# A GRU recurrence in two halves: VectorE does all four operations of half a before those of half b

**Profiler page.** How to read it: one execution, slowest core, us unless ns; L and a number is a source line. 1 busy time by engine, 2 the same in 40 slices (tenths; PEclk the granted TensorE clock), 3 DMA queues, 4 the chain that set the end, 5 groups by cost and what they waited for, 6 DMA issues and landing times.

```text
span 550.6 us, 18654 instructions; the slowest of 8 cores (547.7 to 550.6 us)
## 1 busy us (share of the span) xinstructions
PE 535.3 (97%) x7716; PEld 468.2 (85%) x7716; DVE 320.7 (58%) x1003; ACT 252.2 (46%) x824; POOL 58.2 (11%) x118
## 2 busy tenths in 40 slices
PE   7979999999989999998999999999999999999997
PEld 7968888888887888887989888888888999998886
DVE  5446666667767766655246676238337677774224
ACT  4635555555554555555434525414434127565210
POOL 0000001110111002100000000000001562000051
PEclk9999999999999999999999999999999989999999
DMA  7951313001533211110052533323231102260002
GB/s 185 306 166 29 110 31 110 4 23 42 170 104 98 80 61 42 40 43 1 8 146 81 153 106 130 90 58 109 84 97 39 58 2 78 79 190 1 0 2 76
DMA packets 24485, 44.53 MB, mean 81 GB/s; under 512 B 3664, under 2 KB 4944, under 8 KB 24400
## 3 DMA queue, kind: packets, MB, share of 16 engines
q1 hardware_dynamic: 24400, 43.33, 26.7%
HBM read 42.27 MB, written 1.05 MB: 79 GB/s over the span
## 4 chain that ended last, share of the span: by engine, by line
PE 52%; DVE 1%; issue 1%; ACT 0%; POOL 0%; DVEq 0%; POOLq 0%
PE ps_u L971 45%; PE ps_gates_odd L1158 2%; PE ps_gates_even L1129 2%; PE ps_gates_even L1139 1%; PE ps_gates_odd L1096 1%; DVE normed_lo L510 0%; PE ps_ln L1184 0%; PE ps_gates_odd L1184 0%; PE ps_ln L1191 0%; PE ps_gates_odd L1191 0%; DVE ps_u L918 0%; DVE y L921 0%; PE ps_gates_even L1184 0%; PE ps_gates_even L1191 0%; DVE ln_centered L507 0%
## 5 line engine op out<-in xcount | busy, mean ns | idle before, releaser
L870 DVE TENSOR_TENSOR w_lo<-raw,w_hi 128x512 fp32r<-128x512 f32 x96 | 66.1, 698 | 53.7 <-ACT w_hi L694 52.6
L1096 PE MATMUL ps_gates_even<-whh,h 128*32 128x192 f32 x2048 | 91.2, 329 | 5.0 <-DMA whh<-in_whh 2.6
L1096 PE MATMUL ps_gates_odd<-whh,h 128*32 128x192 f32 x2048 | 90.7, 329 | 3.4 <-DVE h L846 3.3
L1096 PEld LDWEIGHTS ps_gates_even<-whh,h 128*32 128x32 f32 x2048 | 77.6, 138 | 16.5 <-DVE h L846 8.4
L1096 PEld LDWEIGHTS ps_gates_odd<-whh,h 128*32 128x32 f32 x2048 | 78.0, 138 | 15.3 <-DVE h L846 10.0
L675 ACT ACTIVATE rz<-rz_turned 128x32 f32<-128x32 f32 x128 | 30.6, 239 | 99.6 <-DVE rz_turned L822 92.1
L694 ACT CAST w_hi<-raw 128x512 fp32r<-128x512 f32 x96 | 57.3, 618 | 1.4 <-PE ps_u L971 1.4
L971 PE MATMUL ps_u<-normed_hi,w_hi 128*128 128x256 f32 (+1 forms) x252 | 52.6, 331 | 0.6 <-DVE normed_lo L510 0.5
L971 PE MATMUL ps_u<-normed_hi,w_lo 128*128 128x256 f32 (+1 forms) x252 | 51.0, 324 | 0.0
L971 PE MATMUL ps_u<-normed_lo,w_hi 128*128 128x256 f32 (+1 forms) x252 | 50.8, 323 | 0.0
L605 POOL TENSOR_TENSOR residual<-xT,h 128x32 f32<-128x32 f32 x64 | 22.3, 349 | 212.9 <-DVE h L846 212.9
(11 more groups left out here) (146 smaller groups left out, 786.3 us busy)
## 6 DMA issues: line engine op xcount, KB each, us to landing
raw<-in_w SPq DMA_DIRECT2D x32, 256.0 KB, 2.8
raw<-in_ada SPq DMA_DIRECT2D x24, 256.0 KB, 4.0
raw<-in_wq SPq DMA_DIRECT2D x21, 256.0 KB, 3.1
raw<-in_wk SPq DMA_DIRECT2D x20, 256.0 KB, 3.1
raw<-in_wv SPq DMA_DIRECT2D x16, 256.0 KB, 2.6
raw<-in_wo SPq DMA_DIRECT2D x16, 256.0 KB, 3.4
wih<-in_wih SPq DMA_DIRECT2D x12, 256.0 KB, 6.7
whh<-in_whh SPq DMA_DIRECT2D x4, 768.0 KB, 12.5
```

Source lines behind the costliest of these rows:

```text
L870: nc.vector.tensor_tensor(piece(w)[1][:], src, piece(w)[0][:].bitcast(F32), ALU.subtract).then_inc(s_w_lo, 1)
L1096: last = nc.tensor.matmul(ps_gates[s // ROWS % 2][j * QUARTER:(j + 1) * QUARTER, x2], h[s % ROWS][:, k // 2, :, k % 2, 1], whh[:, k, j, x2 ...
```

**Timings so far.**

| | us |
|---|---|
| median of 3 runs | 553.54 (552.53 to 554.55) |
| the profiled execution, time | 552.41 |
| its span, slowest core | 550.6 |
| PE busy in the span | 535.3 (97%) |
| DVE busy | 320.7 (58%) |
| ACT busy | 252.2 (46%) |

**Task.**

```python
def cell(h, x):                       # GRU over T = 64 steps, D = 512
    gi = x @ W_ih + b_ih
    gh = h @ W_hh + b_hh
    r = sigmoid(i_r + h_r)
    z = sigmoid(i_z + h_z)
    n = tanh(i_n + r * h_n)
    h_new = (1.0 - z) * n + z * h
    return (h_new, h_new)

x = x + GRU(cond, x)                  # sequential over 64 steps
x = x + transformer_block(x, cond)    # adaptive layer norm, attention of 16 heads, MLP of 2048
```

**Modification.** In every step VectorE's program order changes. Before: turn, candidate and keep of half a, turn of half b, state of half a, then candidate, keep and state of half b. After: turn, candidate, keep and state of half a, then the same four of half b. Nothing else is changed.

```diff
                     a, b = half(0, s), half(1, s)
-                    for step in (*a[:3], b[0], a[3], *b[1:]):
+                    for step in (*a, *b):
                         step()
```

**Predicted.** The prediction took the recurrence to be bound by a loop of latencies through half a, with no engine full. Adding 2.5 us (loop moved to half b) and 3.4 us (weight pieces) gave +5.9, 559.5 us, range 553.5 to 566.0.

**Effect.** Change in run time: +1.1%.

The changed kernel takes 559.12 us (558.47 to 560.25) against 553.4 us, a ratio of 1.0107 with a 95% interval of 1.0092 to 1.0122. The whole difference lies in the recurrence. From half a's turn in step 1 to that in step 63 the eight cores took 219.6 us before and take 226.0 to 226.2 us now, which is 6.5 us more; what comes behind the turn of step 63 takes 295.0 to 297.0 us before and 295.2 to 296.7 us after.

What follows compares the result with a forecast made beforehand.

Steps and rivals of the forecast that it cites:

- a loop of latencies through half a: In the 64 recurrence steps, no engine is full; half a's loop from turn to next turn sets the 3.51 us period.
- Half a's state was to start 1.13 us behind its turn: VectorE order in each step: half a's state starts at 60.92, 0.21 us earlier, and half b's turn only behind it, at 61.10.
- The loop was to move over to half b: Recurrence steps: TensorE waits 0.25 us for half b's later state; period 3.55 instead of 3.51 us, 2.5 us over 63 steps.
- The weight piece: In 16 steps, a subtraction split behind half b ends after the turn is due: 0.21 us more each, 3.4 us in all.
- The way to the other side: If half b still comes in time, the loop shortens by 0.21 us in 63 steps, giving 540 us; chance of faster 0.09.
- the sum of 5.9 us: Whole kernel: 2.5 us from the loop through half b plus 3.4 us from the weight pieces, giving 559.5 us.

**Why the prediction was right, and where its parts were not.**

The main cause: with half a's state moved ahead of half b's turn, half b's state comes 0.28 us later (2.38 instead of 2.10 us behind half a's turn), TensorE waits for it after 24 of its 64 loads, and the step takes 3.61 to 3.62 instead of 3.51 us. One run held only half b back, by a dummy reduction on VectorE in the kernel before, with half a untouched: half b's state came at 2.37 to 2.38 us, the period was 3.60 us, and the recurrence grew by 4.8 us, against 6.5 us for the change. Another kept the changed order but took away TensorE's early wait for half b (it used half a's state for those products, so its values are others): the recurrence took 215.9 to 216.2 us, against 226.0 to 226.2 us in the changed kernel. Steps 9 and 45, 0.27 and 0.25 us longer than the plain ones, stayed so in that run; their cause is open.

Point by point:

- The forecast had the recurrence bound by a loop of latencies through half a, with no engine full. Right, and with less room than the forecast thought. With the loop shortened, steps that also give TensorE other work stopped at 3.46 us, both in the kernel without the early wait and in one that moved only half b's second transpose behind half a's state, and in the first of these TensorE's products started 0.40 us behind half a's state there, against 0.27 where it had none. In the kernel before these steps took 3.51 us. So TensorE's own work stood only 0.05 us behind the loop.
- Half a's state was to start 1.13 us behind its turn, and half b's turn only behind that. Right: 1.13 measured; half b's turn at 1.27 (1.31 forecast, as the turn starts 0.14 us behind the state's start and not a full 0.18), its state at 2.38 (2.44 forecast). TensorE's wait for it is 0.26 to 0.27 us (0.25 forecast).
- The loop was to move over to half b, with a period of 3.55 us, for +2.5 us. The mechanism was right, the term was mis-sized: 3.61 to 3.62 us, or about +6.4 us over 62 steps. The way from half b's state to the next turn was taken as 0.24 + 0.87 = 1.11 us; measured it is 1.24, of which 0.28 to TensorE's first load and 0.95 to 0.96 from there to the turn. These 0.13 us too little were in part hidden by the 0.06 us by which half b's state was put too late. The 0.87 came from spreading the 2.84 us shown for 64 products evenly over them, which puts the 24th too late. In the kernel before the next work on TensorE begins 2.66 us behind the first product (61.37 to 64.03):

```profile
61.37 2.84 PE L1096 MATMUL ps_gates_even<-whh,h 128*32 128x192 f32 x64
...
64.03 1.05 PE L1069 MATMUL ps_u<-xT,wih 128*32 128x256 f32 x16
```

So by an even share 24 products take 24/64 x 2.66 = 1.00 us, and 1.93 - 1.00 = 0.93 is left, nearer to what was measured. The Trainium skill, Perfetto Trace Analysis, section Tensor Engine Instruction (MATMUL, LD_WEIGHTS), says that a matmul's end in the profile is estimated from the instruction and not observed. The trace fits that: the duration shown is 0.18 us longer than the time after which other work starts. Such a sum is better made from starts than from ends.
- The weight piece was to delay the turn by another 0.21 us in 16 steps, for +3.4 us. Wrong. Their mean rose by 0.11 us (3.573 to 3.684), as all steps did. With VectorE's queue full the next turn starts 3.61 us behind the last, not 3.76: half b's state moved by 0.28 us and not 0.34, and the next turn starts 0.62 us behind the subtraction's start, ahead of the end of its 0.69 us. That is just when the turn is due by half b. Once the wait for half b was taken away, 12 of these 16 steps took 3.58 to 3.62 us, while nearly all others fell to 3.48 us or less.
- The way to the other side: if half b came in time, the loop would shorten by 0.21 us and the time would be 540 us. The condition failed, and the size was wrong too: without TensorE's wait for half b the kernel took 548.5 us where the kernel before took 551.4. Steps with other work on TensorE stopped at 3.46 us, those with a weight piece at 3.61 us, and only the rest came down to 3.33 us, near the 3.30 us that 540 us asks for.

That the sum of 5.9 us met the 5.7 measured (6.5 in the recurrence alone) was luck: one term was 3.9 us too small and the other 3.4 us too large, and two small effects that were not forecast nearly cancel: every fourth step no longer has its 0.08 us extra (-1.2 us), and single steps are longer (+1.4 us). What carried the direction was the comparison of half b's lateness (0.3 us) with its slack. The slack lies between 0.09 us, which a short dummy reduction added without moving the period of 3.51 us, and the 0.27 us of the longer one, which moved it. By the measured 1.24 us it is 3.51 - 1.24 - 2.10 = 0.17 us.

The Trainium skill, Perfetto Trace Analysis, section Identifying the Most-Contended Engine, holds matmul busy time to be a poor measure of how close a kernel is to the roofline, and names MFU and the busy share of the weight loads in its place. Here matmul busy time rose from 97% to 98% while the kernel became slower, and the loads' went from 85% to 83%, which is the right direction.

**What to carry to other kernels.**

In a recurrence split in two halves, write each half's way as a loop: from its operation back to itself, by start times; the longer one is the period. An engine's order is a trade between the two, and moving one half ahead pays only up to the slack of the other: here 0.21 us gained on half a cost 0.28 us on half b, which had about 0.17. Moving only the part that is not needed yet (half b's second transpose) behind half a's state kept both early enough and gave 0.8% in place of losing 1.1%. Before counting on a shorter loop, add up the fullest engine's own work in a step: here it stopped the gain at 3.46 us.

**What the runs showed of the hardware.**

- A VectorE operation can start before the end shown of the one ahead of it: the turn started 0.62 us behind the start of a subtraction of 0.69 us, in the changed kernel and in the one without the early wait. A queue's time is better summed by start-to-start distances.
- The same state scan of 128x32 shows 0.18 us where it starts right behind another VectorE operation and 0.22 to 0.23 us where VectorE had been waiting for the tanh; TensorE's first load starts 0.24 us behind its start in the first case and 0.28 us in the second. So a state moved behind an idle stretch has about 0.04 us more to its reader.
- Steps repeat to 0.02 us on all eight cores (but for steps 32 and 55 of the changed kernel, where single cores are 0.22 and 0.03 us off), and so do the odd ones: in steps 9 and 45 of the changed kernel half a's state starts 0.27 us later than in the rest (1.40 instead of 1.13 us), on every core. In step 9 the tanh ahead of it starts 0.88 us behind the turn, as in the steps beside it. With TensorE's early wait for half b taken away both are as late (1.40 and 1.39 us); with half b held back in the old order neither is late (1.35 us, as in all its steps); with only half b's second transpose moved, step 9 is (1.51 instead of 1.22 us) and step 45 is not. The cause was not settled.
- Every fourth step took 0.08 us more before. The code has TensorE wait for the seeds of the next four steps there, but they were in place 2.5 us earlier (97.76 us, the loads begin at 100.24), and the idle time is put down to no engine. The first load starts 0.30 us behind half a's state instead of 0.24, and the turn 1.95 us behind that instead of 1.93. No run tested why. The kernel before:

```profile
97.33 0.43 DVE L813 STREAM_TRANSPOSE ps_gates_odd<-gi 128x256 f32<-128x256 f32 x1
...
99.94 0.18 DVE L846 TENSOR_TENSOR_SCAN h<-omz,n_zh 128x32 f32<-128x32 f32 x1
...
100.24 2.52 PEld L1096 LDWEIGHTS ps_gates_odd<-whh,h 128*32 128x32 f32 x64 [0.46 <-issue]
...
102.19 0.32 DVE L822 STREAM_TRANSPOSE rz_turned<-ps_gates_odd 128x128 f32<-128x128 f32 x1 [0.68 <-PE ps_gates_odd L1096]
```
